# Five products that nobody reads, taken out of TensorE's order at the change of batch

## The edit

The keys `idle` are taken out of the list, and with them the branch of TensorE that issues their products. In each batch one product goes from behind the last `ot`, one from behind the last `tr`, one from behind the transposes `at`, and two from behind the first transposes `xt`. No other key, wait, bank or operand changes.

```diff
@@ def project(h):
         if h == 0:
             o.extend(("xt", h, k) for k in range(KD))
-            o.append(("idle", "xt", 2))
             o.extend([("nb_last", 6), ("nb_last", 7)])
@@ sequence_order()
-    o.extend([("av", NU - 1, TT - 1, 0), ("av", NU - 1, TT - 1, 1), ("ot", NU - 1), ("idle", "ot", 1), ("tr", NU - 1)])
-    o.append(("idle", "dv", 1))
+    o.extend([("av", NU - 1, TT - 1, 0), ("av", NU - 1, TT - 1, 1), ("ot", NU - 1), ("tr", NU - 1)])
     o.extend(("at", 1, k) for k in range(KD))
-    o.append(("idle", "at", 1))
     for t in range(TT, NT):
@@ turn(b) of TensorE
-                    elif k == "idle":
-
-                        for _ in range(key[2]):
-                            mm(bank[3], ident[:], w_f2[:, 0:2, :].rearrange("p a n -> p (a n)"), start=True, stop=True)
```

## The computation

```python
x = L0_attn_x                                  # (16, 1024, 256)
x = _layernorm(x + _L0_attn_ref(x, ...))       # linear attention with decay, 8 heads of 64, gated
x = _layernorm(x + _L0_ffn_ref(x, ...))        # token shift, sigmoid(r) * (relu(k)^2 @ W_v)
x = _layernorm(x + _L1_attn_ref(x, ...))       # softmax attention, 16 query heads, 4 key heads of 16
x = _layernorm(x + _L1_ffn_ref(x, ...))        # 256 -> 1024 with a sine, relu, -> 256
return x
```

## Where the time went without the edit

| what | value |
|---|---|
| profiled execution, its own time | 6994.8 us |
| its span | 6993.1 us |
| TensorE busy | 6472.8 us, 93% |
| VectorE busy | 4884.8 us, 70% |
| ScalarE busy | 3678.2 us, 53% |
| mean granted clock of TensorE | 0.983 |
| the unread products (L1228) | 160 records, median 593 ns |
| clock in 2 us windows from 1742 us | 0.97, 0.50, 0.68, then 1.00 |
| clock in 4 us windows, 2164 to 2204 us | 1.00 in each |
| idle of TensorE before 2385.51 us | 1.58 us |
| idle of TensorE before 2174.81 us | 1.87 us |
| one pair of unread products (4 records) | 1.88 us at 2175.74, 2.78 us at 1745.47 |

### Its profile

One profiled execution on the slowest core, in us unless ns is written; L12 is line 12 of the kernel. 1 busy time (PEld: TensorE's weight loads), 2 busy tenths in 40 slices (PEclk: granted clock), 3 DMA queues, 4 the chain that ended last, 5 costly groups with the idle time before them and its releaser, 6 DMA issues.

```text
span 6993.1 us, 119693 instructions
## 1 busy us (share of the span) xinstructions
PE 6472.8 (93%) x35616; PEld 3555.5 (51%) x35616; DVE 4884.8 (70%) x9803; ACT 3678.2 (53%) x4903; POOL 1219.2 (17%) x1826
## 2 busy tenths in 40 slices
PE   6899999999999999999999999999999999999998
PEld 5355373553736536364363644636446374553734
DVE  4867668576685766857678586785867758677585
ACT  3453735537455474544646446464464645647455
POOL 1013021130211203012030120302203022130212
PEclk9899999999999999999999999999999999999999
DMA  1302011020110201102011020110301103011020
GB/s 46 50 8 43 17 31 30 8 46 18 31 26 8 46 18 31 26 8 51 13 31 26 8 51 13 31 26 8 56 8 31 26 8 56 8 31 29 16 44 7
DMA packets 144384, 187.36 MB, mean 27 GB/s; under 512 B 32736, under 2 KB 76768, under 8 KB 143712
## 3 DMA queue, kind: packets, MB, share of 16 engines
q1 hardware_dynamic: 143712, 179.00, 13.8%
HBM read 124.38 MB, written 50.33 MB: 25 GB/s over the span
## 4 chain that ended last, share of the span: by engine, by line
PE 55%; issue 21%; DVE 12%; POOL 7%; ACT 2%; DVEq 1%; SPq 1%; DMA 0%; POOLq 0%; ACTq 0%
PE banks L1179 15%; PE bank L1393 10%; PE bank L1361 9%; DVE neg L1090 5%; PE banks L1381 5%; PE banks L1425 4%; PE bank L1179 3%; PE bank L1292 3%; DVE neg L1082 2%; POOL r L739 2%; PE banks L1190 2%; PE bank L1290 1%; ACT r L859 1%; POOL ln_s L722 1%; PE bank L1190 1%
## 5 line engine op out<-in xcount | busy, mean ns | idle before, releaser
L859 ACT ACTIVATE r<-banks 128x1024 f32<-128x1024 f32 x2048 | 2002.4, 1024 | 560.4 <-PE banks L1381 558.6
L1090 DVE TENSOR_REDUCE neg<-bank 128x1 f32<-128x512 f32 x2560 | 1646.7, 685 | 471.6 <-PE bank L1361 468.1
L1393 PE MATMUL bank<-r,v_aug 128*32 128x512 f32 x8192 | 1108.3, 615 | 10.1 <-ACT r L859 10.1
L1082 DVE TENSOR_REDUCE neg<-bank 128x1 f32<-128x1024 f32 x768 | 919.4, 1219 | 147.9 <-PE bank L1361 141.0
L720 POOL TENSOR_TENSOR ln_s<-ln_s,cols 128x1 f32<-128x1 f32 x512 | 131.1, 256 | 3821.5 <-DVE ln_s L956 3821.5
L1425 PE MATMUL banks<-w_f,r 128*128 128x256 f32 x2048 | 566.3, 403 | 24.2 <-DVE r L1137 16.0
L1412 PE MATMUL banks<-r_a,w_f 128*128 128x512 f32 x1024 | 539.4, 636 | 33.7 <-DVE r L1137 33.3
L1425 PEld LDWEIGHTS banks<-w_f,r 128*128 128x128 f32 x2048 | 351.4, 189 | 180.1 <-issue 99.8
L739 POOL TENSOR_TENSOR r<-r 128x512 f32<-128x512 f32 x256 | 326.1, 1274 | 517.7 <-DVE r L1128 517.1
L714 POOL TENSOR_TENSOR r<-r 128x256 f32<-128x256 f32 x256 | 198.0, 773 | 1131.3 <-DVE r L1027 1131.3
L814 ACT ACTIVATE r<-banks 128x512 f32<-128x512 f32 x128 | 76.1, 595 | 502.3 <-PE banks L1190 502.3
(11 more groups left out here) (171 smaller groups left out, 11502.9 us busy)
## 6 DMA issues: line engine op xcount, KB each, us to landing
q_scratch<-q_parts SPq DMA_DIRECT2D x64, 512.0 KB, 4.3
q_first<-q_scratch SPq DMA_DIRECT2D x192, 128.0 KB, 4.5
q_second<-q_scratch SPq DMA_DIRECT2D x192, 128.0 KB, 6.1
q_own<-q_scratch SPq DMA_DIRECT2D x192, 128.0 KB, 7.8
q_late<-q_scratch SPq DMA_DIRECT2D x192, 128.0 KB, 6.3
xs<-x SPq DMA_DIRECT2D x64, 256.0 KB, 2.8
out<-xf SPq DMA_DIRECT2D x32, 512.0 KB, 3.0
w_f<-W SPq DMA_DIRECT2D x2, 1024.0 KB, 9.2
```

The source lines that it names most:

```text
L859: a(probs[:, 4 * (c % 2) + h, :], ps03[:, lo:lo + 2, :].rearrange("p a n -> p (a n)"), ACT.Exp, scale=1.0 / HD ** 0.5).then_inc(S["p"], 1)
L1082: last = v.tensor_reduce(neg[:, u % 2, n:n + 1], ps47[:, lo:lo + 2, :].rearrange("p a n -> p (a n)"), AX.X, ALU.max, negate=True).then_inc ...
L1090: v.tensor_reduce(neg2[:, n, r:r + 1], src, AX.X, ALU.max, negate=True).then_inc(S["mx"], 1)
L1393: last = mm(bank[7][32 * h:32 * h + 32, :], v_aug[:, TT * r + c, u % KV, :], probs[:, 4 * (c % 2) + h, r * HALF:(r + 1) * HALF], start=(c ...
```

## On the chip

New time over old: 1.0044, so close to no change.

| | before | after |
|---|---|---|
| median, six runs each | 6991.98 us (6986.15 to 6999.50) | 7024.24 us (7014.39 to 7029.42) |
| ratio, 95% interval | | 1.0044 (1.0032 to 1.0057) |
| span of the profiled execution | 6993.1 us | 7019.8 us |
| mean granted clock | 0.983 | 0.975 |

A forecast was written before the change was run, and what follows sets the result against it. It took TensorE's granted clock, falling onto projections that run without a break, as the bound. Direct gain near 0 plus 15 changes at 1.7 to 3.2 us, middle 38 us: 6996.9 + 38 = 7035 us, range 6995 to 7062 us.

The forecast's parts named there:

- No direct gain: At the change of batch, products fit inside waits for ScalarE's and VectorE's copies; removing them directly gains near 0 us.
- The fall of the clock: Without the products, idle TensorE gets a lower granted clock at most of the 15 changes, costing 26 to 48 us.
- its place: The fall would land on the projections behind the change of batch, where each microsecond lost stays lost to the end.
- the gaps of about 1 us in the tail: Without the products, 1 us gaps open three times in the 5 us of the end of the batch; no separate cost.
- The price per fall: Each of 15 changes of batch loses 1.7 to 3.2 us, together 26 to 48 us, middle near 38 us.
- The rival: At low clock the pair took 2.78 not 1.88 us, delaying the projection; without it about 6985 us; chance faster 0.08.

## Review

### Why the prediction was right, and what it had wrong

**The main cause.** TensorE's granted clock falls to 1.2 GHz at every change of batch once the unread products are gone: in the profiled executions in 15 of 15 changes, against 4 of 15 before, counted from the last copy of the attention bank to 25 us into the new batch's projections. The mean clock went from 0.983 to 0.975, and the kernel from 6992.0 to 7024.2 us. Around the new batch's transposes it is the amount of work in the pair that counts, and not the presence of its instructions: with the pair alone cut from 512 to 64 columns and everything else as before, the kernel took 7013.7 us, and with all five products cut so 7018.8 us. In the tail of the old batch (from that copy to the output projection) 64 columns did as well as 512: with the three single products alone cut so the kernel took 6994.4 us, against 6993.8 us. In one and the same program, the one with the three single products left out, the time went from 6997.1 us at a mean clock of 0.981 to 7025.2 us at 0.975.

**No direct gain, as forecast.** The prediction said that the products stand inside waits for ScalarE's and VectorE's copies, so taking them out gives back about nothing. From the start of the new batch's transposes to the first projection it is 2.75 us with the pair (2174.81 to 2177.56 us) and 2.75 us without it (2186.60 to 2189.35 us), with the clock at 1.00 in both. Changes of batch with no fall of the clock took 12.38 to 13.05 us without the three single products and 12.50 to 13.14 us with them. TensorE was busy 16.8 us less, and the kernel ended no earlier for it.

**The fall of the clock, as forecast; its place, not.** The prediction put the fall at most changes and on the projections of the new batch, which keep TensorE busy without a break. It came at all 15, but in 12 of them in the tail of the old batch. There two idle gaps of 0.88 and 1.00 us stand close together; the clock fell at the end of the second or up to 0.8 us behind it, and before a third gap of 0.77 us opened. Behind the fall the eight transposes of the divided result took 1.93 instead of 1.09 us and the output projection 5.78 instead of 3.72 us. The step that failed is the place: the gaps of about 1 us in the tail were named, but no price was given for a fall there. The Trainium skill, "TensorE: Matmul & The Clock Gate", section "A second HAM failure mode: psum-queue depth-cycling", says that short idle times between groups of matmuls, if frequent, make the clock go back and forth between half and full. The trace agrees for these 12 changes: neither of the two gaps ahead of the fall was over 1.00 us. Two more changes had the same two gaps of 0.88 and 1.00 us, and the clock stayed up through their tail, so the gaps alone do not settle it each time.

**The price per fall.** The prediction took 1.7 to 3.2 us for each of 15 changes, 38 us in the middle; the measured loss is 32 us, 2.1 us per change. That this lies inside is partly luck, since the parts differ from what was said. A fall in the tail is long, 6.83 us, but cheap: the 12 changes with it took 14.55 us in the mean, the 11 of before with no fall 12.73 us, so 1.8 us each. The output projection ended 2.85 us later, but the idle time ahead of the new batch's transposes, 2.0 us in the mean before, shrank to 0.9 us and took up part of it. The sum also did not take off the four falls that the kernel before already had (14.11 us for such a change, 1.4 us each), and put nothing for the rest of the turns, where 8.2 us were lost. A fall on the projections costs about half of its length. With only the pair left out, 14 of 15 changes had a fall at the start, low clock around the change rose by 78.5 us, and the kernel took 7030.9 us, 37 us more (33.8 us between the profiled executions). Low clock in all is then a poor measure of the loss: 347 us in the full change for 26.7 us of span, but 310 us for 33.8 us with the pair alone out.

**The two losses do not add.** The pair left out alone costs 37 us and the three alone 16 us (7009.5 us against 6993.7 us), and together they cost 32 us and not 53. In the full change each of the 12 changes with a fall in the tail had none at the projections: the cheap fall came in place of the dear one.

**Two things that the pair does.** The prediction gave it one: to keep the clock from falling on the projections. In the three profiled kernels with the whole pair no fall began behind the new batch's transposes; in those with the pair out or narrow, and no fall in the tail, 19 did in 45 changes. But falls also begin ahead of the pair's place, in the idle time before the transposes or while they run. Those lasted 3.41 us with the whole pair (seven of seven), and 6.83 us (15) or 10.24 us (three) with the pair left out or cut to 64 columns. So the products also shorten a fall that has come.

**What stays open.** Some 10.8 of the 26.7 us between the profiled executions are not in the 15 changes of batch, but in the rest of the turns, the passes of the loop over one batch (8.2 us), and in the first turn (2.6 us). The three falls at the first projections lie there, with 9.0 us of low clock. The remaining low clock in these 15 turns is also longer, 180.9 against 153.6 us, in stretches that the edit does not touch, and turns of before with more of it are longer too (417.0 us with 6.8 us, 419.5 us with 13.7 us, 420.6 us with 17.1 us). So this part of the loss goes with the clock as well. Why more low clock falls there, whether from where a turn begins or by chance of this execution, was not isolated.

**The rival.** The way to a faster kernel was that the pair itself, slow at a low clock, holds up the projections. It does when a fall has come already. With the pair, and the clock low at the transposes that start at 1743.77 us, the first projection came 3.92 us behind their start:

```profile
1747.69 0.79 PE L1179 MATMUL banks<-x_high,w_in_high 128*128 128x512 f32 x1
```

With the pair left out it came 3.47 us behind (1320.41 to 1323.88 us). That is 0.45 us at each of 4 changes, some 2 us in all, where the prediction named 6985 us, 12 us less than before, without a sum for it. The falls without the pair cost far more: no run without the pair's columns was under 7010 us.

### What to carry to other kernels

Before idle-looking work of TensorE is taken out, read the granted clock behind the gaps that it fills, and ask what runs there: a low clock behind which an engine waits anyway cost 1.8 us a time here, and one on products that wait for nothing cost half its length. A filler may be as small as the clock allows, and it is to be sized gap by gap: 64 columns were enough in the three gaps of the tail, and not behind the new batch's transposes. Whether the third product of the tail is needed was not tried: the clock fell before its gap opened. An effect of this kind is shown by leaving out each group of fillers alone, since two groups guarded against falls of which only one would come.

### What the runs showed of the hardware that was not expected

- Gaps of 0.88 and 1.00 us within 3 us brought the clock down in 12 of 15 changes with all products out, and in 10 of 15 with the three single ones out. The fall of 6.83 us began before the third gap, of 0.77 us, had opened. With a product of 64 columns in each, gaps of 0.51 and 0.83 us brought it down in none of 30 changes (two kernels).
- A fall that began around the new batch's transposes lasted 3.41 us with four records of 512 columns behind them (seven of seven), and 6.83 or 10.24 us with 64 columns or none there (18 of 18).
- The same program gave 6997.1 to 7025.2 us in 11 runs, a spread of 28 us or 0.4%, as the mean clock went from 0.981 to 0.975; the kernel before spread by 13 us in six runs, and one later run of it took 7070.2 us at 0.934.
